# Eight-stage MetaFormer kernel: preparing later stages' weights piecewise on Pool instead of in one block on Vector

**Trace summary.** The page is one execution under the profiler, slowest core; times in us unless marked ns, Lnnn a source line. Parts: engine busy times, 40 slices in busy tenths (PEclk is TensorE's granted clock), DMA queues, the critical chain, the costliest instruction groups (busy, mean ns, idle before and its releaser), DMA issues.

```text
span 1253.2 us, 17519 instructions
## 1 busy us (share of the span) xinstructions
PE 993.4 (79%) x4690; PEld 607.0 (48%) x4690; DVE 705.2 (56%) x2469; ACT 478.2 (38%) x903; POOL 458.7 (37%) x1308
## 2 busy tenths in 40 slices
PE   2444368877789899888888987779899566899998
PEld 2444356665455455554444444545555444444443
DVE  3555756554455555544366565667665543666653
ACT  1222201113544555544254444433434111466665
POOL 4555535654054333454542431125554310111010
PEclk9999999555799987988976787787877766899999
DMA  4400000000000000000000000000000000000000
GB/s 72 78 0 0 1 1 0 0 1 1 1 1 1 0 0 0 0 0 2 1 1 0 0 0 1 0 1 1 0 0 1 0 0 1 1 9 4 8 4 9
DMA packets 26340, 6.27 MB, mean 5 GB/s; under 512 B 24054, under 2 KB 26230, under 8 KB 26294
## 3 DMA queue, kind: packets, MB, share of 16 engines
q1 hardware_dynamic: 26294, 5.73, 2.5%
HBM read 4.68 MB, written 1.05 MB: 5 GB/s over the span
## 4 chain that ended last, share of the span: by engine, by line
PE 44%; issue 13%; DVE 10%; ACT 4%; POOL 2%; DVEq 0%; ACTq 0%; POOLq 0%
PE banks L1373 7%; PE banks L1200 6%; PE banks L1091 4%; PE banks L1092 3%; PE banks L1022 3%; PE banks L1500 3%; PE banks L1390 2%; PE banks L1397 2%; PE banks L1192 2%; DVE V L1651 2%; PE banks L1341 2%; DVE weighted L1913 2%; DVE summed L1917 2%; PE banks L1155 1%; PE banks L1176 1%
## 5 line engine op out<-in xcount | busy, mean ns | idle before, releaser
L903 ACT ACTIVATE scratch<-banks,b 128x512 f32<-128x512 f32 x224 | 144.6, 683 | 57.1 <-PE banks L1092 53.9
L1373 PE MATMUL banks<-scratch,W 128*64 128x512 f32 (+1 forms) x448 | 157.3, 688 | 0.5
L1808 DVE TENSOR_TENSOR scratch<-banks,XR 128x1024 f32<-128x1024 f32 x72 | 87.5, 1224 | 103.5 <-PE banks L1192 76.5
L1091 PE MATMUL banks<-VS,W_hi 128*128 128x512 f32 x240 | 121.8, 507 | 2.2 <-DVE X L1982 1.0
L643 POOL TENSOR_TENSOR rstd<-vareps,neghalf 128x4 f32<-128x4 f32 x64 | 67.5, 1054 | 136.8 <-DVE vareps L1639 131.2
L701 ACT ACTIVATE VS<-banks 64x256 fp32r<-64x256 f32 x112 | 42.5, 379 | 190.2 <-PE banks L1065 175.0
L1065 PE MATMUL banks<-ident,V 128*128 128x128 f32 x128 | 33.1, 348 | 93.8 <-DVE V L1651 90.7
L1092 PE MATMUL banks<-VS,W_lo 128*128 128x512 f32 x240 | 107.3, 447 | 0.0
L1913 DVE SCALAR_TENSOR_TENSOR weighted<-banks,b,cwide 128x512 f32<-128x512 f32 x72 | 53.9, 749 | 86.4 <-PE banks L1373 85.8
L1651 DVE TENSOR_SCALAR V<-X,moments,rstd 128x64 f32 (+1 forms) x256 | 62.9, 309 | 57.1 <-POOL rstd L643 35.5
L1200 PE MATMUL banks<-scratch,region 128*64 128x256 f32 x576 | 90.3, 440 | 3.6 <-DVE scratch L1808 3.6
(11 more groups left out here) (280 smaller groups left out, 2114.9 us busy)
## 6 DMA issues: line engine op xcount, KB each, us to landing
X<-in_x SPq DMA_DIRECT2D x8, 128.0 KB, 2.6
region<-in_L_ffn_W SPq DMA_DIRECT2D x2, 512.0 KB
out<-X SPq DMA_DIRECT2D x8, 128.0 KB, 2.0
W<-in_L_ffn_W SPq DMA_DIRECT2D x1, 512.0 KB
region<-in_L_ffn_W SPq DMA_DIRECT2D x2, 256.0 KB
scratch<-in_L_conv_kernel SPq DMA_DIRECT2D x2, 144.0 KB
W<-in_L_ffn_W SPq DMA_DIRECT2D x1, 256.0 KB
region<-in_L_ffn_w SPq DMA_DIRECT2D x2, 128.0 KB
```

Source lines behind the costliest of these rows:

```text
L903: act.activation(hid[:, c % 4, :], bank[c % 2][:, :], ACT.Gelu, bias=b1[s][:, w:w + 1]).then_inc(h_ready, 1)
L1091: pe.matmul(out, hi, VS[u][:], start=True, stop=False)
L1373: ins = pe.matmul(y, W2[s][:, w, :], hid[:, c % 4, :], start=opens, stop=closes, skip_group_check=True)
L1808: vec.tensor_tensor(S[:, k % 3], pair(p), xr, ALU.mult).then_inc(s_ready, 1)
```

**Timings so far.**

| what | us |
|---|---|
| median of 3 runs | 1260.85 |
| lowest, highest | 1257.79, 1271.09 |
| the profiled execution's own time | 1254.95 |
| its span, first to last instruction | 1253.2 |
| PE busy | 993.4 (79%) |
| DVE busy | 705.2 (56%) |
| ACT busy | 478.2 (38%) |
| POOL busy | 458.7 (37%) |

**Task.**

```
x = x + gate(LN(x))                 # stage 1, s = 0
t = t + topk_ffn(LN(t))             # stage 2, s = 1: half the tokens, hidden 256
x = x + deform_conv(LN(x))          # stage 3, s = 2: 3x3 taps, bilinear samples
t = t + moe8(LN(t))                 # stage 4, s = 3: 8 experts, top 2
x = x + squared_relu_attention(...) # stage 5, s = 4
t = t + moe8(LN(t))                 # stage 6, s = 5
x = x + conv3x3(LN(x), w / sigma)   # stage 7, s = 6
t = t + moe8(LN(t))                 # stage 8, s = 7
```

```
xe = xn[None, :, :] * ln_g[:, None, :] + ln_b[:, None, :]
h  = gelu(einsum('end,edh->enh', xe, W1) + b1)
```

**Change tried.** Vector keeps only the split of W1 of stage 2. The rest is done by Pool in pieces, and counted by a new semaphore `split_ready` that PE waits for ahead of stages 3, 4 and 8. Before stage 2's loop Pool splits KC and OMK; in each of stage 3's four rounds, behind the front of u = 0, it splits a quarter of W1 of stages 4 and 6 and (in three of them) a third of Ki, twice; in each of stage 7's rounds, behind the rstd of u = 0, it scales and splits a quarter of W1 of stage 8. PE's three transposes, Vector's four copies out of them, the 16 shift products and their addition move to the start of stage 4; of the six warm products there, four stand between the shift products. `cwide_rows` (the buffer of the experts' wide weights, used from stage 4 on) takes W1 of stages 4 and 6 and OMK; KC and W1 of stage 8 get buffers of their own.

The diff, cut to its core: sizes and buffers, Pool (the call in the loop body, `split`, `split_later`, and what stands ahead of stage 2's loop), PE (`last_bias` and `expert_start`), and what is left of Vector's `later_weights`.

```diff
+W1_SLICES = {1: 2, 3: E, 5: E // 2, 7: 2 * E}
+SPLITS = {2: 2, 3: 16, 7: 20}
...
-        OMK = view(scratch, 0, (TAPS, 3 * TAPS))
+        cwide_rows = sb("cwide", [P, PAIRS * BLK])
+        OMK = view(cwide_rows, 1536, (TAPS, 3 * TAPS))
...
+        W1 = {1: view(region, 0, (2, P)), 3: view(cwide_rows, 0, (E, P)), 5: view(cwide_rows, 1024, (E // 2, P)),
+              7: sb("W1_7", [P, 2 * E, P])[:]}
...
+                    if u == 0 and s in (2, 6):
+                        split_later(i, s, wrap)
+
+            def split(hi, raw, lo, first=None):
+
+                link(pool.tensor_copy(hi, raw))
+                pool.tensor_tensor(lo, raw, (first or hi).bitcast(F32), ALU.subtract).then_inc(split_ready, 1)
+
+            def split_later(i, s, wrap):
+
+                if s == 2:
+                    part = bass.ds(i * 2, 2)
+                    split(W1_hi[3][:, part, :], W1[3][:, part, :], W1_lo[3][:, part, :])
+                    part = bass.ds(i, 1)
+                    split(W1_hi[5][:, part, :], W1[5][:, part, :], W1_lo[5][:, part, :])
+                    if not wrap:
+                        part = bass.ds(i * 3, 3)
+                        for rows in (slice(0, C), slice(C, P)):
+                            split(Ki_cols[rows, part, 0, :], Ki[:, part, :], Ki_cols[rows, part, 1, :], Ki_cols[0:C, part, 0, :])
+                if s == 6:
+                    pool.wait_ge(set_vec, 4)
+                    w = W1[7][:, bass.ds(i * 4, 4), :].rearrange("p (e j) h -> p e (j h)", j=2)
+                    g = lngT[:, 0, bass.ds(i * 2, 2)].rearrange("p (e o) -> p e o", o=1).to_broadcast([P, 2, 2 * P])
+                    link(pool.tensor_tensor(w, w, g, ALU.mult))
+                    part = bass.ds(i * 4, 4)
+                    split(W1_hi[7][:, part, :], W1[7][:, part, :], W1_lo[7][:, part, :])
+                rewind()
...
+                if s == 1:
+                    pool.wait_ge(w_loaded, 16 * len(loads))
+                    split(KC_hi[:], KC[:].rearrange("p k f -> p (k f)"), KC_lo[:])
+                    split(OMK_cols[:, :, 0, 0:3 * TAPS], OMK, OMK_cols[:, :, 1, 0:3 * TAPS])
+                    rewind()
...
+            def last_bias():
+
+                pe.wait_ge(set_vec, 3)
                 for c in range(MOE[7]):
-                    ins = pe.matmul(bank[3][:, c:c + 1], W1[7][0:C, c, :], lngT[0:C, 1, c // 2:c // 2 + 1],
+                    ins = pe.matmul(bank[5][:, PIX + c:PIX + c + 1], W1[7][0:C, c, :], lngT[0:C, 1, c // 2:c // 2 + 1],
                                     start=True, stop=True)
+                    if c % 4 == 3:
+                        warm(bank[4], 1)
                 ins.then_inc(set_pe, 1)
...
+                if s != 5:
+                    pe.wait_ge(split_ready, SPLITS[s])
                 first(0, 0, s, units_of(s)[0])
                 pe.wait_ge(vt_ready, NB * s + 1)
                 logits(MOE0[s], s, 0)
+                if s == 3:
+                    turned_weights()
                 warm(bank[4], 2)
                 pe.wait_ge(lg_ready, MOE0[s] + 1)
-                warm(bank[4], 6 if s == 3 else 2)
+                if s == 3:
+                    last_bias()
+                warm(bank[4], 2)
                 turn_cw(MOE0[s], PAIR0[s], 0)
...
+                link(vec.tensor_copy(W1_hi[1][:], W1[1]))
+                vec.tensor_tensor(W1_lo[1][:], W1[1], W1_hi[1][:].bitcast(F32), ALU.subtract).then_inc(set_vec, 1)
```

More of the change, by code:

```diff
@@ L182, in metaformer @@
         bg = {3: sb("bg3", [P, E]), 7: sb("bg7", [P, E])}
-        W1 = {1: view(region, 0, (2, P)), 3: view(region, 256, (E, P)), 5: view(region, 1280, (E // 2, P)),
-              7: view(region, 1792, (2 * E, P))}
-        W1_hi = {s: sb(f"W1_hi{s}", [P, W1[s].shape[1], P], F32R) for s in W1}
-        W1_lo = {s: sb(f"W1_lo{s}", [P, W1[s].shape[1], P], F32R) for s in W1}
+        W1_hi = {s: sb(f"W1_hi{s}", [P, n, P], F32R) for s, n in W1_SLICES.items()}
+        W1_lo = {s: sb(f"W1_lo{s}", [P, n, P], F32R) for s, n in W1_SLICES.items()}
+        W1 = {1: view(region, 0, (2, P)), 3: view(cwide_rows, 0, (E, P)), 5: view(cwide_rows, 1024, (E // 2, P)),
+              7: sb("W1_7", [P, 2 * E, P])[:]}
         W2 = {3: sb("W2_3", [P, E, C]), 5: sb("W2_5", [P, E // 2, 2 * C]), 7: sb("W2_7", [P, 2 * E, C])}
@@ L207, in metaformer @@
         select = sb("select", [2 * E, PAIRS, P], F32R)
-        cwide = sb("cwide", [P, PAIRS, BLK])
+        cwide = cwide_rows[:].rearrange("p (j n) -> p j n", j=PAIRS)
         weighted = sb("weighted", [P, BLK])
@@ L263, in metaformer @@
         set_vec = sem("set_vec")
+        split_ready = sem("split_ready")
         var_ready = sem("var_ready")
@@ L916, in expert_start @@
             def expert_start(s):
+                if s == 7:
+                    act.wait_ge(set_vec, 4)
                 gelus(0, 0, s, units_of(s)[0])
@@ L1538, in _ @@
                     if s == 1:
-                        later_weights()
+                        pe.wait_ge(set_vec, 2)
                     prep(1, s, 1)
@@ L1600, in later_weights @@
                 vec.wait_ge(w_loaded, 16 * len(loads))
-                for s in (1, 3, 5):
-                    mark(vec.tensor_copy(W1_hi[s][:], W1[s]))
-                for rows in (slice(0, C), slice(C, P)):
-                    mark(vec.tensor_copy(Ki_cols[rows, :, 0, :], Ki[:]))
-                mark(vec.tensor_copy(OMK_cols[:, :, 0, 0:3 * TAPS], OMK))
-                mark(vec.tensor_copy(KC_hi[:], KC.rearrange("p k f -> p (k f)")))
-                settle()
-                for s in (1, 3, 5):
-                    mark(vec.tensor_tensor(W1_lo[s][:], W1[s], W1_hi[s][:].bitcast(F32), ALU.subtract))
@@ L1610, in later_weights @@
-                for rows in (slice(0, C), slice(C, P)):
-                    mark(vec.tensor_tensor(Ki_cols[rows, :, 1, :], Ki[:], Ki_cols[0:C, :, 0, :].bitcast(F32), ALU.subtract))
-                mark(vec.tensor_tensor(OMK_cols[:, :, 1, 0:3 * TAPS], OMK, OMK_cols[:, :, 0, 0:3 * TAPS].bitcast(F32),
-                                       ALU.subtract))
-                mark(vec.tensor_tensor(KC_lo[:], KC.rearrange("p k f -> p (k f)"), KC_hi[:].bitcast(F32), ALU.subtract))
+                link(vec.tensor_copy(W1_hi[1][:], W1[1]))
@@ L1615, in later_weights, with turned_weights @@
+                vec.tensor_tensor(W1_lo[1][:], W1[1], W1_hi[1][:].bitcast(F32), ALU.subtract).then_inc(set_vec, 1)
+                rewind()
+            def turned_weights():
                 vec.wait_ge(set_pe, 2)
                 for rows in (slice(0, C), slice(C, P)):
-                    mark(vec.tensor_copy(Wg[5][rows], bank[2][0:C, 0:E]))
-                    mark(vec.tensor_copy(lngT[rows], bank[2][0:C, E:3 * E].rearrange("c (j e) -> c j e", j=2)))
+                    mark(vec.tensor_copy(Wg[5][rows], bank[5][0:C, 0:E]))
+                    mark(vec.tensor_copy(lngT[rows], bank[5][0:C, E:3 * E].rearrange("c (j e) -> c j e", j=2)))
@@ L1619, in later_weights, with last_bias @@
                 settle()
                 vec.nop().then_inc(set_vec, 1)
+            def last_bias():
                 vec.wait_ge(set_pe, 3)
-                mark(vec.tensor_tensor(b1[7][:], b1[7][:], bank[3][:, 0:MOE[7]], ALU.add))
-                for e in range(E):
-                    w = W1[7][:, 2 * e:2 * e + 2, :]
-                    mark(vec.tensor_scalar(w, w, lngT[:, 0, e:e + 1], None, ALU.mult))
-                settle()
-                link(vec.tensor_copy(W1_hi[7][:], W1[7]))
-                link(vec.tensor_tensor(W1_lo[7][:], W1[7], W1_hi[7][:].bitcast(F32), ALU.subtract))
@@ L1629, in later_weights @@
-                vec.nop().then_inc(set_vec, 1)
-                rewind()
+                vec.tensor_tensor(b1[7][:], b1[7][:], bank[5][:, PIX:PIX + MOE[7]], ALU.add).then_inc(set_vec, 1)
             def stats_of(src, eps, ready):
```

12 lines of the change are left out of this document (5 added, 7 removed).

**Forecast.** No engine was saturated, so dependencies set the end, with the largest hole at stage 2's start. Terms -14.3 + 0.5 + 0.5 + 0 + 0.3 + 1.0 = -12.0 us gave 1249 us from the median; range 1242 to 1260.

**Outcome.** Change in run time: -1.1%.

The changed kernel takes 1246.25 us (median of four runs, 1242.48 to 1251.82), the kernel before 1260.13 (1257.79 to 1271.09): ratio 0.989, 95% interval 0.984 to 0.994. The difference of the medians is 13.9 us.

A forecast was written before the change was run, and what follows sets the result against it.

The forecast's parts named there:

- Stage 2's start: Second block's rstd starts at 159.15 us instead of 173.48, with Pool late next after Vector's block shrinks: -14.3 us.
- KC and OMK: Four split instructions on Pool behind stage 2's rstd, 3.5 us in a 7.45 us gap, perhaps holding V: +0.5 us.
- Rival C: Vector held throughout Pool's wide instructions, +3.5 us at stage 2 and at XN: -6.5, 1254 us; chance 0.13.
- Stage 3's pieces: Copies and subtractions on Pool, 4.4 to 5.0 us a round against 5.1 slack: +0.5 us for three rounds.
- rival E: Pool's two-input elements cost so much that pieces outgrow their slack and Vector is held: up to 1280 us; chance 0.07.
- B: Vector isn't held at all and PE keeps its clock at stage 4: -14.8, 1246 us; chance 0.28.
- Stage 4's start: Shift products moved to PE there, done about when cw is ready: 0, or -1 us if the clock stays up.
- D: Shift products don't hold the clock; PE is last at stage 4's start, 5.5 us late: -6.5, 1254 us; chance 0.09.
- rival F: Clock levels in stages 4 to 7 fall on other products, up to 7 us either way; chance 0.06.
- Stage 7: Pool's W1 pieces for stage 8: +0.3 us in the loop at 3.75 slack, +1.0 at XN at its end.
- The sum: All terms over the whole kernel together: -12.0 us, giving 1249 us from the median.
- the prediction's own signs: Wrong if stage 2 gains under 10 us, or stages 3 to 7 together give back more than 6.

The follow-up runs named there:

- e1: Changed kernel with Pool computing rstd of stage 2's second block ahead of front at the end of stage 1: median 1243.5 us, ratio to before 0.982.
- e5: Changed kernel with Vector taking back all weight splits but stage 8's W1, Pool having no pieces in stage 3: median 1251.7 us, ratio 0.989.
- e9: e8 and e4 together, plus Pool's power of the logits and rstd ahead of stage 3's last front: median 1233.2 us, ratio 0.976.
- e6: Changed kernel with each of stage 3's pieces made twice, to the same buffers: median 1259.6 us, ratio 0.998.
- e4: Changed kernel without the four warm products between the shift products at stage 4's start: median 1251.6 us, ratio 0.989.
- e7: Changed kernel with e1, e3 and e4 together: median 1241.9 us, ratio 0.981.
- e10: Kernel before, with ten warm products in place of six behind the logits at stage 4's start: median 1267.6 us, ratio 1.002.
- e11: Kernel before, with fifteen warm products in place of six behind the logits at stage 4's start: median 1255.9 us, ratio 0.994.
- e3: Changed kernel with stage 8's pieces ahead of the rstd of u = 0 in stage 7's rounds: median 1240.1 us, ratio 0.983.
- e0: The changed kernel run again with nothing edited: median 1251.2 us, ratio 0.989 of before.
- e8: Changed kernel with e1 and e3 together: median 1240.2 us, ratio 0.980.
- e2: Changed kernel with the KC and OMK split moved into Pool's idle time ahead of seg3 of stage 1's last round: median 1247.9 us.

**Why the prediction was right, and where it was not.**

**Stage 2's start** was forecast at -14.3 and rstd came 14.0 us earlier, at 159.44 against 159.15, for the reason given: Pool is what is late next (e1), and Vector's wide instructions had stretched Pool's small ones, by 3.8 us in e5. The block took 22 us of Vector and was worth 14, or 12.5 where PE starts.

**KC and OMK** were put down as +0.5 and cost 1.5. This term was mis-sized. That Pool's small instructions lengthened no V said nothing of these, which are wide: two of V's four instructions lasted until the wide one of Pool beside them ended. The rule of the Trainium skill (SBUF — State Buffer, Who interferes with whom), that whoever issues first keeps the shared pair for the whole instruction, agrees with 636 and 1384 ns here. Rival C read it as holding V for Pool's whole sequence, 3.5 us; but V went on wherever one of Pool's instructions ended, and was done before the last of them; the measured price is 1.5.

**Stage 3's pieces**: forecast 0.5 at a slack of 5.1 us and 4.4 to 5.0 us of work. They took 4.4 and cost nothing that shows (e9 beside e5); doubled, they cost 10.0 (e6). The per-element price of 2.2 ns that this and rival E rested on was right: 1264 ns for 512 elements, forecast 1310. The scaling, put at the same price as the subtraction, took 1039. E is refuted.

**B's number.** The median of 1246.3 is the one that rival B gives, but its condition isn't met: Vector was held, by 1.5 us at V and 1.0 at XN.

**Stage 4's start**: forecast 0, or -1 if the clock stayed up, and wrong in both steps. PE was late by 3.0 us, which is D's condition; the shift products with the warm ones between them fell to half clock from 613 on, two at 1.05 us and two at 1.86. And D's price of 5.5 us didn't follow: with a PE that isn't idle ahead of the turn of cw, the clock granted behind the first block was 0.84 to 0.91 in place of 0.78. In all 14 profiles stage 4 behind its first block takes 125.4 to 125.6 us where PE waited 3.3 to 6.8 us there (before, e4, e7, e10), and 113.9 to 119.7 where it didn't wait. I had looked at the clock of the next few us only. Shown is that the stage changes its form when the wait is made (e4) and when it is taken away (e9, e11). Not shown is by what path a wait at the head of the stage reaches through all of it, nor why stage 6 gives part of it back: its first block takes 32 to 33 us in the ten profiles with a short stage 4 and 27.1 or 27.2 in the four with a long one, and 118 to 132 us behind it, 118.3 and 124.4 with the same instructions up to there (e3, e0). That bears on rival F, whose 7 us either way was nearly the size found at each place (-8.7 and +8.8), though the two cancel: +0.1 over stages 4 and 6 in the first pair of profiles.

**Stage 7**: loop 0.3 forecast, 0 found; XN +1.0 forecast and found (1.98 against 0.98). What I missed is that this microsecond comes with 2.0 to 2.2 more in stage 8 (e3). In the two stretches of 10 us that begin 8.8 and 18.8 us behind the last block of stage 7 the clock was granted at 0.79 and 0.70, against 0.83 and 0.82 before.

**The sum** was -12.0 and the medians differ by 13.9, but the parts don't say the same: -12.5 in stage 2, 0 in stage 3, +0.1 in stages 4 and 6, -0.7 in stage 5, +3.7 in stages 7 and 8 make about -9. Stage 3 is put at 0 there, though the profiled pair differs by +4.0 in it, which is why the pair shows only 5.3: the profiled execution of before had 64.6 us for the first block of stage 3, where e10 and e11, equal to it up to there, have 66.9 and 66.8, and 250.0 behind it, where they have 250.7 and 251.7. What makes the medians differ by some 4.5 us more than this isn't shown. One place where executions of before could be longer than the profiled one is stage 6: e10, with a stage 4 like that of before, took 132.0 us behind its first block there, against 120.6. By the prediction's own signs, stage 2 gained 12.5 (under 10 would have been wrong) and stages 3 to 7 of the profiled pair gave back 5.0 (over 6 would have been). That the total hit is in part luck: the clock in stages 4 to 6 moves this kernel by more than any term but the first.

**What to carry to other kernels.**

Before moving work from a late engine, find the engine that is late next and order its program too: here two edits of order on Pool (e8, ratio 0.980 against 0.989) gave nearly as much again as the move of the weights. Wide instructions of Pool belong where Vector is idle or has slack; that Pool is idle there isn't enough (e2). Directly behind an rstd that Vector waits for was a bad place at both ends (1.5 us at V, 1.0 at XN). Where PE waits for some us at the head of a stage, look at the granted clock of the whole stage behind it, and test with useless products before trusting any saving there.

**What the runs showed that was not expected.**

A wait of 3.3 to 6.8 us of PE at one place goes with a granted clock of 0.78 for the 125 us of stage 4 that follow, and no wait with 0.88 to 0.91 (114 to 116 us) in all profiles but one, with the same 388 products. The change, e0, e1 and e6 agree within 0.2 us in stage 4, at starts from 596 to 611 us of the span, so the levels can be as regular as the instructions are; but e2, with the same start of the stage and no wait, took 119.7 at 0.84. Behind a stage 4 of the short form, stage 6 itself has two forms, 118 and 124.5 us, for the same instructions; what picks one isn't shown. A microsecond at XN goes with 3.0 to 3.5 us in the end.
